# Flamingo block: gate products spread over the quarters, router and sort one iteration sooner, late low parts on GpSimd

## The chip, the cores and the metric

One core of a Trainium2 chip runs the whole block. The metric is the device time of one execution in microseconds, the median of the runs shown. Engines: TensorE (PE), VectorE (DVE), ScalarE (ACT), GpSimd (POOL) and SyncE (SP), which issues nearly all DMAs.

## What is computed

Inputs are 32 sequences of 64 rows with 512 columns, and a context of the same shape. Cut to what matters:

```python
x = x + tanh(g_xattn[0]) * xattn(layernorm(x), ctx, Wq, Wk, Wv, Wo, qw, kw)   # 32 heads, 8 kv heads, head size 128
h = layernorm(x)
ratio = mean|h[:, 19:]| / (mean|h[:, :19]| + 1e-8)        # one number a sequence
scores = softmax(concat([h, ratio]) @ gate_w + gate_b)    # 3 experts
top_val, top_idx = top_k(scores, 2); top_val /= sum(top_val) + 1e-8
moe = sum_i top_val[..., i] * expert[top_idx[:, 0, i]](h) # the experts of a sequence are those of its first row
x = x + tanh(g_ffn[0]) * moe                              # expert: act(h @ w1 + b1) @ w2 + b2; tanh, gelu, silu
```

All products are made in three float32r passes, of a high and a low part of either operand.

## The kernel before, in words

A **cell** is 128 rows (two sequences); there are 16 cells, four to a **quarter**. An **iteration** takes the four cells of a quarter through two kv heads; four iterations make a quarter, 16 in all (0 to 15). An iteration has eight **units**: unit s is cell s % 4 with kv head s // 4. In units 0 to 3 ("long") k and v of a cell are projected as well; units 4 to 7 ("tight") have none of this. The engines run hand-written streams in a fixed order, tied by semaphores: in unit i TensorE projects q(i), turns q(i-1), projects the output of unit i-4, weighs v for i-3, turns the probabilities of i-2 and makes the scores of i-1 (line 1345).

VectorE's order in a unit (function `iteration`, from line 1048): row maxima of i-2 (line 836), normalise of i-2 (841, 843), q sums of i (796, 798), scaling of q(i) (803) after GpSimd's power (514), in long units k and v, the sum into y of i-4 (849), low parts of o (813) and p (808). In the first three quarters each iteration also prepares one cell of the next quarter: layer norm (769, 758 to 766, 774), two sets of transposes, high and low parts (790, 792).

SP loads 20 pieces of weights (256 KB) per iteration into a ring of four slots; piece j waits until GpSimd has made the low part of piece j-4 (lines 372 to 378). ScalarE makes the high part (573), GpSimd the low part (519). x and context rows of the next cell have a buffer each (`xrow`, `crow`, `load_rows`, line 388).

The second half of the block needs, for each row, the dot products with three gate columns, the mean absolute value and the statistics of the new x. In `before` the **gates** of a quarter's four cells are made in one iteration of the last quarter: iterations 12, 13, 14 for the quarters 2, 0, 1 (`GATED`, line 1107), reloaded into y where needed (`load_gated`). At the end of unit 3 VectorE takes four bn_stats (853), the moments and a sum over the gate weights (1115); in units 4 to 7 three dots each (867), on rows that are not normalised, with the shift put right at the end (`g_keep`). The masks that sum over a sequence's rows lie in `cst` from the start.

Iteration 15 runs the **router and sort** of the first 12 cells (`last_unit`, line 1045): strength sums on TensorE in unit 0 (1375), router steps in units 0 to 3, sort steps in units 3 to 5. Each step is a chain of short VectorE instructions (`link`). Then SP loads the sorted tiles of rows (`load_tile`), and VectorE normalises the first (`h_rows`, 1132) in unit 7.

The **tail** works on 18 tiles with two expert steps each (up, activation, down), while the last attention units are still ending. Twelve late weight pieces are split there: low parts of the even ones on GpSimd (564), of the odd ones on VectorE (`late_low`, 1160). Gates, router and sort of the last four cells follow from step 3 on (`later`, line 1249).

## Time and profile before

| | |
|---|---|
| median of 3 runs | 1740.47 us (1739.27 to 1741.79) |
| the profiled execution | 1741.06 us, its span 1739.3 us |
| TensorE busy | 1669.4 us (96%), 8908 matmuls |
| VectorE, ScalarE, GpSimd busy | 1070.0, 877.6, 630.7 us |
| mean granted clock | 0.989 |
| DMA | 121.94 MB, mean 70 GB/s |

The profile is of one execution. Busy time is the time in which an engine ran at least one instruction; a busy share of an engine is a mean over stages, and what a stage is worth is read from the wait that ends last in it. Matmul ends are modelled.

### The profile page before, as it was taken

How to read it: one execution, taken by the hardware profiler on the slowest of the kernel's cores; microseconds unless marked ns; L12 is line 12 of the kernel's file. 1: busy time of each engine (PE TensorE's matmuls, PEld its weight loads, DVE VectorE, ACT ScalarE, POOL GpSimd, SP SyncE). 2: the span in 40 equal slices, each digit the busy share in tenths (PEclk: the TensorE clock that was granted, in tenths of full speed). 3: DMA queues.
4: the chain of work that ended last, by engine and by line, in shares of the span. 5: the costliest groups of instructions: out<-in, count | busy, mean ns of one | idle time of the engine just before them, and what ended most of it. 6: DMA issues, size and time to landing. Idle time of an engine off the chain costs nothing.

```text
span 1739.3 us, 28547 instructions
## 1 busy us (share of the span) xinstructions
PE 1669.4 (96%) x8908; PEld 1419.3 (82%) x8908; DVE 1070.0 (62%) x2155; ACT 877.6 (50%) x2647; POOL 630.7 (36%) x551
## 2 busy tenths in 40 slices
PE   7999999999999999999999999979889898899998
PEld 5888888888888888888888888868778677778886
DVE  5666555655555656555565655566666667687764
ACT  4655545455555554545464545454354544545443
POOL 3444444443435353534343535343342444300000
PEclk9999999999999999999999999989999899999999
DMA  4322212121412121214131313122120222411111
GB/s 134 116 74 61 72 55 78 48 86 43 139 42 90 42 85 39 88 40 142 36 97 36 97 36 103 37 79 78 47 82 28 73 73 68 159 38 44 44 44 31
DMA packets 76742, 121.94 MB, mean 70 GB/s; under 512 B 10368, under 2 KB 27008, under 8 KB 76672
## 3 DMA queue, kind: packets, MB, share of 16 engines
q1 hardware_dynamic: 75664, 120.48, 23.1%
q8 instruction: 36, 0.59, 0.1%
q10 hardware_dynamic: 1008, 0.59, 0.1%
q14 instruction: 34, 0.28, 0.1%
HBM read 112.06 MB, written 8.98 MB: 70 GB/s over the span
## 4 chain that ended last, share of the span: by engine, by line
issue 50%; POOL 26%; PE 14%; DVE 5%; ACT 2%; DMA 1%; POOLq 1%; SPq 0%; DVEq 0%; ACTq 0%
POOL w_lo L519 20%; POOL ssk L514 3%; POOL ssq L514 1%; PE ps_kv L1286 1%; PE ps_kv L1288 1%; PE ps_kv L1287 1%; PE ps_q L1286 1%; PE ps_q L1288 1%; PE ps_q L1287 1%; PE ps_o L1288 1%; PE ps_o L1286 1%; PE ps_o L1287 1%; PE ps_s L1286 1%; PE ps_s L1288 1%; PE ps_s L1287 1%
## 5 line engine op out<-in xcount | busy, mean ns | idle before, releaser
L519 POOL TENSOR_TENSOR w_lo<-raw,w_hi 128x512 fp32r<-128x512 f32 x316 | 404.2, 1305 | 2.7 <-ACT w_hi L573 2.7
L514 POOL TENSOR_TENSOR ssq<-ssq,half 128x4 f32<-128x4 f32 x128 | 129.1, 1008 | 738.0 <-DVE ssq L798 738.0
L610 ACT ACTIVATE work<-ps_s,nmax 128x128 f32<-128x128 f32 x512 | 181.4, 367 | 300.1 <-DVE nmax L836 300.1
L1286 PE MATMUL ps_kv<-w_hi,kvt_hi 128*128 128x512 f32 x640 | 261.2, 408 | 4.7 <-DVE work L818 4.7
L1288 PE MATMUL ps_kv<-w_hi,kvt_lo 128*128 128x512 f32 x640 | 251.8, 393 | 0.0
L1287 PE MATMUL ps_kv<-w_lo,kvt_hi 128*128 128x512 f32 x640 | 250.2, 391 | 0.0
L1286 PE MATMUL ps_y<-w_hi,parts 128*128 128x512 f32 x512 | 209.1, 408 | 0.4 <-DVE parts L813 0.4
L1287 PE MATMUL ps_y<-w_lo,parts 128*128 128x512 f32 x512 | 200.5, 392 | 0.0
L1288 PE MATMUL ps_y<-w_hi,parts 128*128 128x512 f32 x512 | 200.0, 391 | 0.0
L602 ACT ACTIVATE work<-ps_kv 128x128 f32<-128x128 f32 x256 | 67.5, 280 | 236.5 <-PE ps_kv L1288 236.5
L573 ACT ACTIVATE w_hi<-raw 128x512 fp32r<-128x512 f32 x316 | 179.2, 636 | 6.7 <-DMA raw<-in_L_xattn_Wq 3.7
L590 ACT ACTIVATE parts<-ps_o 128x512 fp32r<-128x512 f32 x128 | 76.9, 601 | 174.6 <-PE ps_o L1288 174.3
L1286 PE MATMUL ps_q<-w_hi,kvt_hi 128*128 128x512 f32 x384 | 161.8, 421 | 1.6 <-DVE kvt_lo L784 0.9
L1288 PE MATMUL ps_q<-w_hi,kvt_lo 128*128 128x512 f32 x384 | 153.2, 399 | 0.0
L1287 PE MATMUL ps_q<-w_lo,kvt_hi 128*128 128x512 f32 x384 | 152.5, 397 | 0.0
L1286 PEld LDWEIGHTS ps_kv<-w_hi,kvt_hi 128*128 128x128 f32 x640 | 121.3, 190 | 29.0 <-DVE work L818 7.3
L1288 PEld LDWEIGHTS ps_kv<-w_hi,kvt_lo 128*128 128x128 f32 x640 | 120.7, 189 | 27.4
L1345 PE MATMUL ps_s<-work 128*128 128x128 f32 x1024 | 140.9, 282 | 0.0
L1287 PEld LDWEIGHTS ps_kv<-w_lo,kvt_hi 128*128 128x128 f32 x640 | 121.5, 190 | 22.8
L803 DVE TENSOR_TENSOR work<-ps_q,ssq 128x512 f32<-128x512 f32 x96 | 66.4, 692 | 106.4 <-POOL ssq L514 106.4
L841 DVE RECIPROCAL rinv<-rsum 128x4 f32<-128x4 f32 x128 | 22.8, 178 | 177.1 <-ACT work L610 175.5
L1345 PEld LDWEIGHTS ps_s<-work 128*128 128x128 f32 x1024 | 129.3, 198 | 1.0 <-DVE work L818 1.0
(323 smaller groups left out, 3582.5 us busy)
## 6 DMA issues: line engine op xcount, KB each, us to landing
raw<-in_L_xattn_Wq SPq DMA_DIRECT2D x128, 256.0 KB, 3.1
raw<-in_L_xattn_Wo SPq DMA_DIRECT2D x128, 256.0 KB, 2.7
raw<-in_L_xattn_Wk SPq DMA_DIRECT2D x30, 256.0 KB, 2.9
raw<-in_L_xattn_Wv SPq DMA_DIRECT2D x30, 256.0 KB, 2.9
raw<-in_L_ffn_w SPq DMA_DIRECT2D x24, 256.0 KB, 2.8
x_scratch<-y SPq DMA_DIRECT2D x4, 1024.0 KB, 5.9
y<-x_scratch SPq DMA_DIRECT2D x28, 130.0 KB, 2.5
out<-y SPq DMA_DIRECT2D x28, 128.0 KB, 2.3
```

The source lines that it names most:

```text
L514: pow_ = lambda out, a, n: nc.gpsimd.tensor_tensor(out, a, half[:, 0:n], ALU.pow)
L519: nc.gpsimd.tensor_tensor(piece_home(w_lo, it, j), raw_piece(it, j), as_fp32(piece_home(w_hi, it, j)), ALU.subtract).then_inc(w_lo_set, 1)
L573: nc.scalar.activation(piece_home(w_hi, it, j), raw_piece(it, j), ACT.Copy).then_inc(w_hi_set, 1)
L590: nc.scalar.activation(oT_hi[:, :, :, :], ps_o[:, :].rearrange("p (b g s) -> p g b s", b=NB, g=GRP), ACT.Copy).then_inc(oThi_set, 1)
L602: last = nc.scalar.activation(khat[:, b, hh, :], kv_all[:, 0, b, hh, :], ACT.Square, accum_out=ssk[:, 0, b * 2 + hh:b * 2 + hh + 1])
L610: last = nc.scalar.activation(prob[:, r, :], ps_s[:, r * HD:(r + 1) * HD], ACT.Exp, bias=nmax[:, r:r + 1], accum_out=rsum[:, r:r + 1])
L803: V.tensor_tensor(qhat[:, :, :], q_bank[s].rearrange("p (g d) -> p g d", g=GRP), ssq[:, 2, :].unsqueeze(2).to_broadcast([P, GRP, HD]), ALU ...
L841: V.reciprocal(rinv[:, :], rsum[:, :]).then_inc(inv_set, 1)
L1286: mm(out, a_hi_, b_hi_, start=k == 0, stop=False)
L1287: mm(out, a_hi_, b_lo_, start=False, stop=False)
L1288: last = mm(out, a_lo_, b_hi_, start=False, stop=k == n - 1)
L1345: last = mm(ps_s[:, r * HD:(r + 1) * HD], qT[:, b, g:g + 2, :].rearrange("p g s -> p (g s)"), kT[:, c, b, hh, :], start=True, stop=True)
```

## The change

The gates are now prepared one cell at a time. In iterations 4 to 11 a cell of the quarter before is done in units 3 to 7 ("short": statistics at the end of unit 3, normalising in unit 4, a dot in each of units 5 to 7). In iterations 12 and 13 two cells each of the third quarter are done, one in units 0 to 3 ("long"), one as before in 3 to 7. The dots are taken on the normalised row in `xn`, ScalarE takes the absolute value in place, and GpSimd copies the results. The gate weights are loaded at the end of iteration 0 and stay. x and context share `xrow`; the masks are loaded into it in iteration 14, behind piece 4. The y of a quarter is loaded one or more iterations later (`load_y`). The router runs in units 0 to 4 of iteration 14, the rest of it and the sort in units 0 to 3 of iteration 15, and unit 7 normalises two tiles. Three tiles are loaded behind piece 17. All twelve late low parts are GpSimd's. The late gates use a normalised copy `h` in the ring of raw pieces.

```diff
-        rows4 = sb("rows4", [P, 4 * D])
-        xrow, crow, xn = rows4[:, 0:D], rows4[:, D:2 * D], rows4[:, 3 * D:4 * D]
-        gw_all = rows4[:, 0:NE * D]
+        rows5 = sb("rows5", [P, 5 * D])
+        xrow, xn, gw_all = rows5[:, 0:D], rows5[:, D:2 * D], rows5[:, 2 * D:5 * D]
...
+        masks = xrow[:, 0:3 * P]
+        m_text, m_vis, m_first = (masks[:, i * P:(i + 1) * P] for i in range(3))
...
-            with eng.Fori((QUARTERS - 1) * ITS, NIT - 1) as it:
+            with eng.Fori(GATED, NIT - 2) as it:
                 body(it, QUARTERS - 1)
+            body(NIT - 2, QUARTERS - 1)
             body(NIT - 1, QUARTERS - 1)
+
+        def gated(it, q):
+            if q in (1, 2):
+                return (("short", it - ITS, it - q * ITS),)
+            if q == QUARTERS - 1 and not isinstance(it, int):
+                return tuple((("long", "short")[j], it * 2 - (2 * GATED - 2 * CELLS) + j, it * 2 - 2 * GATED + j) for j in range(2))
+            return ()
...
+            def load_x(it):
+                p = it + CELLS
+                sp.wait_ge(xn_set, p)
+                sp.wait_ge(ctx_t, p)
+                sp.dma_start(xrow, row(x_rows, p)).then_inc(xrow_in, 16)
+            def load_ctx(it):
+                p = it + CELLS
+                sp.wait_ge(xn_set, p + 1)
+                sp.dma_start(xrow, row(c_rows, p)).then_inc(crow_in, 16)
...
+            load_x(1)
+            sp.wait_ge(lat_t, CELLS)
             sp.dma_start(gw_all, gate_w[0:D, :].rearrange("d e -> (d e)").partition_broadcast(P)).then_inc(gw_in, 16)
...
+            for j in range(TURNS):
+                load_piece(NIT - 2, j)
+                if j == CH:
+                    sp.wait_ge(g_kept, 1 + n12)
+                    sp.wait_ge(ctx_t, NIT)
+                    sp.dma_start(masks, consts[:, P:4 * P]).then_inc(s_masks, 16)
+                    sp.dma_start(b1_sb, b1.rearrange("e d -> (e d)").partition_broadcast(P)).then_inc(b1_in, 16)
             for j in range(24):
                 load_piece(NIT - 1, j)
-                if j == CH:
...
+                if j == 8:
+                    sp.wait_ge(r_gate, 1)
+                    sp.dma_start(x2_rows[:, 0:n12, D:ROW], stat[:, :, :]).then_inc(stat_out, 16)
+                if j == 17:
+                    sp.wait_ge(tab_set, 1)
+                    sp.wait_ge(stat_out, 16)
+                    for t in range(3):
+                        load_tile(t)
...
+            def gate_keep(k):
+                pool.wait_ge(g_dot, k * NE + NE)
+                pool.wait_ge(g_abs, k + 1)
+                at = pool.snap(k)
+                nc.gpsimd.tensor_copy(stat[:, bass.ds(at, 1), 0], gate_mean[:, :])
+                nc.gpsimd.tensor_copy(stat[:, bass.ds(at, 1), 1], gate_rstd[:, :])
+                nc.gpsimd.tensor_copy(hg[:, bass.ds(at, 1), :].rearrange("p a e -> p (a e)"), hgt[:, :]).then_inc(g_kept, 1)
...
+                    for where, k, _cell in gated(it, q):
+                        if where == "long" and s == CELLS - 1 or where == "short" and s == UNITS - 1:
+                            gate_keep(k)
+                        if where == "long" and s == 0 or where == "short" and s == CELLS - 1:
+                            gate_power(k)
...
-            for k in range(0, LATE, 2):
+            for k in range(LATE):
...
+            def gate_strength(k):
+                act_e.wait_ge(g_dot, k * NE + NE)
+                nc.scalar.activation(xn, xn, ACT.Abs, accum_out=asum[:, bass.ds(act_e.snap(k), 1)]).then_inc(g_abs, 1)
...
+            def gate_stats(q, k, row, cell):
+                dve.wait_ge(gw_in, 16)
+                dve.wait_ge(y_added, cell + (q * (UNITS * ITS) - CELLS + 1))
+                dve.wait_ge(g_kept, k + 1)
+                V.bn_stats(gate_stat[0][:, 0, :], row).then_inc(g_stats, 1)
+                moments(1, g_stats, g_mom, g_eps, k, gate_stat)
+            def gate_apply(k, row):
+                dve.wait_ge(g_pow, k + 1)
+                V.tensor_scalar(xn, row, gate_mean[:, 0:1], gate_rstd[:, 0:1], ALU.subtract, ALU.mult).then_inc(g_norm, 1)
+            def gate_dot(k, e, junk):
+                if e == 0:
+                    dve.wait_ge(g_norm, k + 1)
+                else:
+                    dve.wait_ge(g_dot, k * NE + e)
+                V.tensor_tensor_reduce(out=junk, in0=xn, in1=gw_sb[:, :, e], scale=1.0, scalar=0.0,
+                                       op0=ALU.mult, op1=ALU.add, accum_out=hgt[:, e:e + 1]).then_inc(g_dot, 1)
...
-            last_unit = {0: (router_logits,), 1: (router_top,), 2: (router_gates,), 3: (row_stats, sort_rank),
-                         4: (sort_slots,), 5: (sort_place, sort_tables)}
+            chain_steps = {(NIT - 2, 0): (router_sums,), (NIT - 2, 1): (router_logits,), (NIT - 2, 3): (router_top,), (NIT - 2, 4): (picked,),
+                           (NIT - 1, 0): (router_gates, row_stats), (NIT - 1, 1): (sort_rank,), (NIT - 1, 2): (sort_slots,),
+                           (NIT - 1, 3): (sort_place, sort_tables)}
...
                     if since(it, s, 2):
                         normalise(i - 2)
+                    for where, k, cell in gated(it, q):
+                        if where == "short" and s == CELLS:
+                            gate_apply(k, gate_row(q, cell))
+                        if where == "short" and s > CELLS:
+                            gate_dot(k, s - CELLS - 1, khat_all)
...
+                        if where == "long" and s == 1:
+                            gate_apply(k, gate_row(q, cell))
+                        if where == "long" and 1 <= s < CELLS:
+                            gate_dot(k, s - 1, xrow)
+                    for step in chain_steps.get((it, s), ()) if isinstance(it, int) else ():
+                        step(0)
...
                     if s < CELLS:
                         scale_k(it, s)
+                    for where, k, cell in gated(it, q):
+                        if where == "long" and s == 0 or where == "short" and s == CELLS - 1:
+                            gate_stats(q, k, gate_row(q, cell), cell)
...
+                    if final and s == UNITS - 1:
+                        h_rows(0)
+                        h_rows(1)
...
+            def late_apply(k):
+                dve.wait_ge(l_pow, 1)
+                dve.wait_ge(stat_out, 16)
+                dve.wait_ge(f_w_lo, LATE)
+                for c in range(CELLS):
+                    V.tensor_scalar(h[:, c, :], y_last[:, c, :], mean[:, c:c + 1], rstd[:, c:c + 1],
+                                    ALU.subtract, ALU.mult).then_inc(l_norm, 1)
...
-                    if final and s == 0:
+                    if last_but_one and s == 0:
                         pe.wait_ge(qT_set, i)
                         strength_sums(0)
```

## Rows read from the trace of the kernel before

**Rows 1.** Slices of the span, page part 2: TensorE in tenths of 43.5 us

```profile
PE   7999999999999999999999999979889898899998
```

**Rows 2.** Iterations 11 to 15: stretch, length; busy PE PEld DVE ACT POOL; clock, DMA, GB/s

```profile
983.06:1071.69 88.63, 88.63 (x490) 76.14 (x489) 51.66 (x103) 46.54 (x152) 37.66 (x34) 1.00 0.22 68
1071.69:1174.24 102.55, 93.24 (x482) 79.29 (x481) 60.73 (x119) 48.35 (x160) 37.38 (x33) 0.95 0.21 62
1174.24:1276.39 102.15, 90.75 (x482) 76.89 (x481) 65.14 (x129) 47.35 (x158) 38.18 (x33) 0.98 0.21 62
1276.39:1380.49 104.10, 92.80 (x481) 78.31 (x481) 66.48 (x131) 49.16 (x163) 40.13 (x35) 0.96 0.20 61
1380.49:1482.44 101.95, 92.97 (x492) 78.24 (x492) 69.43 (x178) 48.67 (x161) 44.76 (x38) 0.97 0.23 68
```

**Rows 3.** Single units: iteration 11 units 2, 7; iteration 12 units 2, 5

```profile
1011.42:1025.79 14.37, 14.37 (x79) 12.29 (x78) 8.27 (x16) 6.42 (x23) 4.53 (x4) 1.00 0.12 36
1063.68:1071.69 8.01, 8.01 (x47) 6.94 (x47) 4.81 (x11) 5.24 (x15) 4.76 (x5) 1.00 0.55 196
1099.09:1113.00 13.91, 13.91 (x77) 11.89 (x75) 7.08 (x15) 6.42 (x23) 4.52 (x4) 1.00 0.13 39
1138.78:1150.96 12.18, 9.14 (x48) 7.70 (x47) 7.18 (x16) 4.30 (x14) 5.46 (x5) 0.92 0.22 66
```

**Rows 4.** TensorE's waits, iterations 12 to 15: total, times, longest

```profile
PE ps_tp L1327 <- DVE work L843: 36.4, 13, 4.6
```

**Rows 5.** Stretch with TensorE at half clock behind a hole, iteration 13

```profile
1252.71:1256.12 3.41, 3.41 (x15) 3.22 (x16) 2.25 (x5) 3.18 (x7) 2.71 (x3) 0.50 0.00 0
```

**Rows 6.** VectorE in time order, end of iteration 7: start, length

```profile
706.79 0.69 DVE L803 TENSOR_TENSOR work<-ps_q,ssq 128x512 f32<-128x512 f32 x1 [1.12 <-POOL ssq L514]
...
708.51 0.69 DVE L813 TENSOR_TENSOR parts<-ps_o,parts 128x512 fp32r<-128x512 f32 x1 [0.44 <-ACT parts L590]
...
712.18 0.69 DVE L843 TENSOR_TENSOR work<-work,rinv 128x512 f32<-128x512 f32 x1
...
718.33 0.68 DVE L769 BATCH_NORM_STATS2 bnst<-rows 128x6 f32<-128x512 f32 x1
...
719.69 0.16 DVE L766 SCALAR_TENSOR_TENSOR vare<-mom 128x1 f32<-128x1 f32 x1
```

**Rows 7.** Single lines of VectorE, ns min/median/max: dot and apply

```profile
L867 DVE CUSTOM_DVE_ANT_0 rows<-y,rows x36: 832/846/1839, 1143.4 to 1385.3; 128x512 f32<-128x512 f32 x36
...
L774 DVE TENSOR_SCALAR rows<-rows,mean,rstd x12: 534/537/546, 74.8 to 997.9; 128x512 f32<-128x512 f32 x12
```

**Rows 8.** TensorE in time order, around the start of iteration 8

```profile
711.78 0.60 PE L1300 MATMUL ps_tq<-cst,work 128*128 128x128 f32 x4
...
715.69 0.60 PE L1327 MATMUL ps_tp<-cst,work 128*128 128x128 f32 x4
...
725.72 0.39 PE L1286 MATMUL ps_y<-w_hi,parts 128*128 128x512 f32 x1
```

**Rows 9.** Two more single lines: VectorE's tail sum, ScalarE's strength

```profile
L1181 DVE TENSOR_TENSOR work<-work x36: 678/682/1691, 1506.3 to 1726.3; 128x512 f32<-128x512 f32 x36
...
L621 ACT ACTIVATE kvt_lo<-y,nmr,rstd x12: 832/837/839, 1150.6 to 1379.7; 128x512 fp32r<-128x512 f32 x12
```

**Rows 10.** GpSimd in time order, around the start of iteration 8

```profile
713.75 1.01 POOL L514 TENSOR_TENSOR ssq<-ssq,half 128x4 f32<-128x4 f32 x1 [3.25 <-DVE ssq L798]
...
722.75 2.54 POOL L519 TENSOR_TENSOR w_lo<-raw,w_hi 128x512 fp32r<-128x512 f32 x2
```

**Rows 11.** SP's queue there: start, time of the issues

```profile
724.06 1.58 SPq L378 DMA_DIRECT2D raw<-in_L_xattn_Wo  x2
```

**Rows 12.** DMA issues: KB each, median us to landing

```profile
raw<-in_L_xattn_Wq SPq DMA_DIRECT2D x128, 256.0 KB, 3.1
```

**Rows 13.** TensorE's waits in the tail

```profile
PE ps_kv L1293 <- DVE work L1132: 5.3, 2, 3.8
...
PE ps_tq L1293 <- DVE work L1181: 1.4, 1, 1.4
```

More of the change, by code:

```diff
@@ L405, in iteration_loads @@
+            def iteration_loads(it, ctx=True, x=True, y_of=None):
                 for j in range(TURNS):
                     load_piece(it, j)
-                    if gated and j == CH:
-                        load_gated(it)
-                if rows:
-                    load_rows(it + 1)
+                    if y_of is not None and j == CH:
+                        load_y(y_of)
+                    if ctx and j == 7:
+                        load_ctx(it)
+                if x:
+                    load_x(it + 1)
@@ L641, in iteration @@
                         high_piece(it, j)
-                    if q == QUARTERS - 1 and not isinstance(it, int):
-                        for c in {5: (0,), 6: (1, 2), 7: (3,)}.get(s, ()):
-                            strength(g_rows, kvt_lo[:, c * D:(c + 1) * D], it - GATED, c, it * CELLS - GATED * CELLS + c)
+                    for where, k, _cell in gated(it, q):
+                        if where == "long" and s == CELLS - 1 or where == "short" and s == UNITS - 1:
+                            gate_strength(k)
                     if s < CELLS:
                         kv_part(it, s)
-                    if isinstance(it, int) and it == NIT - 1 and s == 1:
+                    if isinstance(it, int) and it == NIT - 2 and s == 2:
                         router_exp(0)
@@ L849, in add_y @@
                 V.tensor_tensor(yt, ps_y[:, :], yt, ALU.add).then_inc(y_added, 1)
-            def g_stats_of(rows, count):
-                for c in range(CELLS):
-                    last = V.bn_stats(bnst[:, c, :], rows[:, c, :])
-                last.then_inc(g_stats, 1)
-                moments(CELLS, g_stats, g_mom, g_eps, count)
-            def g_shift(count):
-                dve.wait_ge(g_pow, count + 1)
-                V.scalar_tensor_tensor(nmr[:, :], mean[:, :], -1.0, rstd[:, :], ALU.mult, ALU.mult).then_inc(g_norm, 1)
@@ L1099, in iteration @@
                         scale_k(it, s)
+                    for where, k, cell in gated(it, q):
+                        if where == "long" and s == 0 or where == "short" and s == CELLS - 1:
+                            gate_stats(q, k, gate_row(q, cell), cell)
                     if start and s == 0:
@@ L1241, in dots @@
                     dve.wait_ge(gw_in2, 16)
-                    g_dots(y_last, gw_late_v, junk_d, late, c)
-                return dots
-            def late_keep(k):
-                dve.wait_ge(stat_out, 32)
-                g_keep(late)
-            later = {3: (late_stats,), 5: (late_shift,), 12: (late_keep, router_sums, router_logits), 14: (router_top,),
+                    dve.wait_ge(l_norm, c + 1)
+                    for e in range(NE):
+                        wait(dve, l_dot, c * NE + e)
+                        V.tensor_tensor_reduce(out=junk_d, in0=h[:, c, :], in1=gw_late_v[:, :, e], scale=1.0, scalar=0.0,
+                                               op0=ALU.mult, op1=ALU.add, accum_out=hg[:, c, e:e + 1]).then_inc(l_dot, 1)
+                return dots
+            later = {3: (late_stats,), 5: (late_apply,), 12: (router_sums, router_logits), 14: (router_top,),
                      15: (router_gates,), 17: (picked, row_stats), 18: (sort_rank,), 19: (sort_slots,), 20: (sort_place,),
@@ L1389, in iteration @@
             def iteration(it, q):
-                start, final = (isinstance(it, int) and it == k for k in (0, NIT - 1))
+                start, last_but_one = (isinstance(it, int) and it == k for k in (0, NIT - 2))
                 par, prep, p = q % 2, prep_stage(it, q), it + CELLS
@@ L1531, in _ @@
             turn_h(1)
-            for k in range(2):
-                pe.wait_ge(f_w_lo[k], 2)
+            pe.wait_ge(f_w_lo, 4)
             up(1)
@@ L1544, in _ @@
             pe.wait_ge(exp_set, N)
-            for k in range(2):
-                pe.wait_ge(f_w_lo[k], 4)
+            pe.wait_ge(f_w_lo, 8)
             down(0)
@@ L1583 @@
     for k, (first, cells) in enumerate(SETS):
-        order = first + (np.arange(cells) - CELLS) % cells
-        rows[f"batch{k}"] = 33 + np.concatenate([NB * order + b for b in range(NB)])
+        rows[f"batch{k}"] = 33 + np.concatenate([NB * (first + np.arange(cells)) + b for b in range(NB)])
     rows = np.concatenate([rows[name] for name in ROW_AT])
```

234 lines of the change are left out of this document (83 added, 151 removed).

## The prediction

> **What bounds the kernel now.** I read the slices of the span first, then the span cut by iteration, then by unit, then the waits of TensorE, then VectorE's and GpSimd's lines in time order. All cuts lie at the end of a unit's score matmuls (line 1345).
>
> TensorE's row of slices is full from the second slice to about the 26th, has holes up to the 35th, and is nearly full again [rows 1]. By iteration [rows 2]: iteration 11 takes 88.63 us and TensorE is busy for all of it; iterations 12 to 15 take 102.55, 102.15, 104.10 and 101.95. The floor of those four is lower than 88.63: in the last quarter nothing is prepared for a next one, and a long unit (the first four of an iteration) without that work takes 13.91 instead of 14.37 [rows 3]. Two units of an iteration have it, so the floor is 88.63 - 2 x 0.46 = 87.71. Four iterations are 410.75 us against 4 x 87.71 = 350.84: **59.9 us are lost there**. Iterations 2 to 11 lose nothing.
>
> Where inside: a tight unit (the last four) takes 8.01 us with TensorE full, but 12.18 in iteration 12 [rows 3]. TensorE's waits in these four iterations are 36.4 us at the transposes of the probabilities, for VectorE's normalise (line 843) [rows 4]. The rest follows from that: 3.41 us at a granted clock of 0.50 (1.2 GHz) right after a hole [rows 5], so 1.7 us are lost per such stretch. Twelve dots, four statistics and a sum over the gate weights stand in VectorE's order in these units, ahead of the row maxima and the normalise on which TensorE waits. So VectorE is the bound in the last quarter, TensorE before it.
>
> **The change, part by part.**
>
> 1. *Gates out of the last quarter.* Iterations 12 to 15 lose their dots in bulk, and 14 and 15 have none. At the floor this gives -59.9. What is put back is costed in 2 to 5.
>
> 2. *One cell per iteration in iterations 4 to 11 ("short").* One bn_stats with its moments: from 718.33 to 719.85, 1.5 us, 1.45 net of the 0.08 by which neighbours overlap. One apply, 0.54 (0.46 net). Three dots at 0.85 (0.80 net each) [rows 6, 7]. These 4.3 us fall into the fourth long unit and the four tight ones. VectorE has little idle time it can shift there: in a tight unit 0.44 us before line 813; the 1.12 before line 803 is GpSimd's answer, which moves along [rows 6]. TensorE however consumes late: the normalise of a tight unit ends at 712.87 and its transposes start at 715.69, **2.82 us of slack**; the scaled q of the unit before ends at 707.48 and is turned at 711.78, 4.30 of slack [rows 6, 8]. Now the lag: 1.45 after the statistics; 1.91 after the apply, 1.76 at the next unit's normalise; a dot adds 0.80 and the o_low wait gives back 0.43, so the normalises of the last three tight units come 1.76, 2.13 and 2.50 late, and scale_q 2.56, 2.93 and 3.30. All are below 2.82 and 4.30, so TensorE should not stall, with 0.3 us to spare. The next long unit absorbs the lag (VectorE is busy 7.08 of 13.91 us there [rows 3]). I take 0.1 us per iteration, 8 x 0.1 = 0.8; bounds 0 and, if every dot were as slow as the slowest of before (1.84, [rows 7]), about 2 us each.
> The dots could be slow where GpSimd works: they read two operands in SBUF and so does its low part. The rows show 0.83 to 1.84 for the same dot, and 0.68 to 1.69 for line 1181 [rows 7, 9]. In a tight unit GpSimd is done with its low parts at 710.5 and idles 3.25 us until VectorE's q sum [rows 10]; with both a little late the dot (from 712.87 on) still falls into that hole, so I take 0.85. The Trainium skill ("SBUF — State Buffer", "Who interferes with whom") states that a VectorE instruction with two SBUF inputs and a GpSimd instruction that reads SBUF exclude each other for the whole of the one that is first; by it the dots cost 0.85 in the hole and up to an instruction more outside, which is the first rival below.
> ScalarE's absolute value (one per cell; nearest row the 0.84 us of the one before [rows 9]) and GpSimd's three copies (bounds 0 and 1.01 each, the power of 128x4 [rows 10]) stand behind the last unit's weights on their engines. I cost them at nothing: GpSimd's 3.25 us cover the copies, and the o_low that waits for ScalarE has 0.44 us and a VectorE that is later still. Without that cover they add 1 us of lag per iteration.
>
> 3. *Iterations 12 and 13 do two cells.* The first ("long") goes into long units, with 6.8 us of idle VectorE each. But its keep on GpSimd comes behind the k power of the fourth unit, and the second cell's statistics wait for it: some 1 us more lag (three copies of at most 1.01, partly after the last k is scaled), so normalise goes past 2.82 in two tight units by 0.4. 0.8 each, 1.6 together; bounds 0 and 6.
>
> 4. *Masks.* They no longer lie in SBUF from the start: SP loads them in iteration 14 behind piece 4, and that load waits until GpSimd has done piece 0 of the same iteration. TensorE's strength sums wait for them in the first unit, ahead of its output projection. In iteration 8 the first two low parts run from 722.75 for 2.54, the first ends at 724.03, SP issues the next two loads from 724.06 in 1.58 [rows 10, 11]; masks in place of the second would be issued at about 724.85 and land 3.1 us later (nearest row: 256 KB in 3.1, the masks are 192 KB [rows 12]), at 727.95. TensorE reaches the place at 725.72 [rows 8]. That is 2.2 us. GpSimd's power and low part follow VectorE's q sum, which is 3.30 - 0.43 = 2.9 us late after a short cell in the iteration before: **5.1 us of wait, and 1.7 us of half clock behind it**, 6.8. Bounds: 0 (no lag, a faster transfer) and 8.2 (a lag of 4.30, beyond which TensorE itself would wait, and the half clock). Behind the waiting TensorE stands everything; VectorE waits too, in the router's sums, for the same bank. The b1 load issued with the masks hides as it did one iteration later.
>
> 5. *Router and sort.* The short VectorE steps that stood in the units of iteration 15 (69.43 us of VectorE against 51.66 in iteration 11, 17.8 more [rows 2]) go to eight units of 14 and 15, seven of them long, at most about 5 us in one (estimate: a quarter of 17.8), into 6.8 of idle time. The last (place and tables) may run 2 us over, under 2.82. 0.5; bounds 0 and 5. Two normalised tiles at the end of iteration 15 need tiles loaded behind piece 17; six loads of half a tile fit into two units.
>
> 6. *Tail.* TensorE waits 5.3 us for the first two normalised tiles and 1.4 for an activation sum [rows 13], and one half-clock stretch costs 1.7: 8.4, with small ones some 9.5. The tile waits go with the earlier sort. VectorE loses six low parts and GpSimd takes them at 1.27 [rows 10]: twelve in a row are 15 us, fed by ScalarE's high parts in the order of need, and TensorE wants the last four only at its second down product. I cost that at nothing; without ScalarE's head start four of them, 5 us, would show. What is late next: the softmax of unit 126, now behind two tiles (0.5 us), and the sum before the second down product (1.4 stays). The late set's apply (4 x 0.46) is new on VectorE: 0.5. So 9.5 - 0.5 - 1.4 - 0.5, about -7.0; bounds 0 and -10.
>
> 7. *Start.* Gate weights (768 KB) are issued before iteration 1's pieces: four issues, about 2 us of SP. ScalarE has the room. 0.5; bounds 0 and 2.
>
> **Sum:** -59.9 + 0.8 + 1.6 + 6.8 + 0.5 - 7.0 + 0.5 = -56.7. The profiled execution took 1741.06 (span 1739.3): 1684.4. The median is 0.6 lower: **1684**.
>
> **Rivals.**
> - *Dots meet GpSimd.* At 1.84 instead of 0.85 the lag passes 2.82 from the third tight unit on: about 2 us in each of ten iterations, +20: 1704. For it: 1.84 was seen; against: the 3.25 us hole. 0.10.
> - *Masks arrive in time* (6.8 less): 1677. Against it: piece 0 must be done first. 0.10.
> - *The tail keeps its time:* the tiles land late because pieces and tiles share SP. +7: 1691. 0.10.
> - *Slower:* the slack of 2.82 is already used up when the first dot comes, because the statistics' power on GpSimd answers late behind the k power and the apply waits. Then all of 2.9 us of added lag shows, with two half-clock stretches: 6.3 in each of ten iterations, +63 in place of 2.4: 1745. It decides from about 2.8 us of wait at the apply. Against: GpSimd is at that power 2 us before the apply is due. 0.03.
> - *The change does not reach the cause:* tight units stay at 12 us for another reason; only the tail gains: about 1733. Against: iterations 0 to 11 have the same units without gates at 8.01. 0.03.
>
> **The numbers.** The forecast has 0.64. The range runs from 1672 (no mask wait, tail -10) to 1704 (the first rival, or several terms at their upper bounds). A measurement of this kernel tells about 0.2%, 3.5 us, from no change. Faster 0.96, within 0.2% 0.01, slower 0.03.
>
> **What would show it.** Iterations 4 to 11 at 88.6 to 88.8 and 12, 13 near 88.5; TensorE waiting for the masks, 5 us, in the first unit of iteration 14 and a clock of 0.50 after it; no wait for the normalise (line 843 before) elsewhere; no wait for a normalised tile in the tail. Wrong if iterations 4 to 11 exceed 89.5, if dots last over 1 us in tight units, or if the mask load lands before TensorE is there.

## The result and the profile after

The changed kernel takes **1688.8 us** (median of 4 runs, 1688.26 to 1688.89) against 1740.15 (median of 4, 1739.27 to 1741.79): a ratio of **0.9703** (95% interval 0.9686 to 0.972), 51 us faster. The forecast was 1684, its range 1672 to 1704. The profiled execution took 1688.89 us, its span 1686.5.

TensorE's row of slices, page part 2, which answers to [rows 1]; the holes from the 26th to the 35th slice are gone:

```profile
PE   6999999999999999999999999999999999999998
```

The same cut as [rows 2], at the ends of the score matmuls: iterations 3, 4, 11, 12, 14 and 15, then the tail (iteration 13 is as 12, 88.04). Columns as there (stretch, length; busy PE, PEld, DVE, ACT, POOL; clock, DMA share, GB/s):

```profile
274.94:363.86 88.92, 88.92 (x489) 76.08 (x489) 52.04 (x103) 46.61 (x152) 37.63 (x34) 1.00 0.21 65
363.86:452.78 88.92, 88.92 (x489) 76.09 (x489) 53.51 (x114) 45.58 (x153) 35.41 (x33) 1.00 0.23 73
986.30:1075.22 88.92, 88.92 (x489) 76.10 (x489) 55.65 (x116) 46.28 (x155) 38.64 (x38) 1.00 0.21 62
1075.22:1163.26 88.04, 88.04 (x481) 75.31 (x481) 57.79 (x118) 46.93 (x157) 40.40 (x41) 1.00 0.26 82
...
1251.30:1347.02 95.72, 92.03 (x492) 78.34 (x491) 55.74 (x121) 47.44 (x155) 40.26 (x38) 0.96 0.22 66
1347.02:1435.05 88.03, 88.03 (x483) 75.32 (x482) 64.06 (x136) 48.28 (x156) 42.56 (x37) 1.00 0.29 82
1435.05:1686.49 251.44, 239.57 (x1177) 197.98 (x1174) 176.72 (x350) 120.28 (x190) 18.99 (x15) 0.99 0.22 58
```

Three things are to be seen. From iteration 2 on, TensorE is busy for the whole of every iteration but one, 14. Iteration 4, which now makes a cell's gates (VectorE 53.51 us), is exactly as long as iteration 3, which makes none (52.04): the gates are hidden. And yet iteration 3 takes 88.92 us where iteration 11 took 88.63 [rows 2]: 0.29 us came into an iteration of which the diff changes only where two rows are loaded.

TensorE's waits from iteration 3 to 15 are one line, where [rows 4] had 13 waits of 36.4 us together:

```profile
PE ps_tq L1399 <- issue: 3.7, 1, 3.7
```

The span fell by 1739.26 - 1686.49 = 52.8 us. By the terms of the prediction:

| term | forecast | measured | from |
|---|---|---|---|
| floor of iterations 12 to 15 | -59.9 | -59.9 | 410.75 to 4 x 87.71, taken over from the forecast; what stands above it is in the terms below |
| 4 to 11, one cell each | +0.8 | 0.0 | 4 and 11 as long as 3 |
| 12, 13, two cells each | +1.6 | 0.0 | 88.04, iteration 15 is 88.03 |
| masks, with the clock | +6.8 | +6.6 | unit 0 of iteration 14: 20.60; 13.97 with the masks there in time (first experiment) |
| router and sort | +0.5 | +1.1 | strength sums 0.44 and picks 0.62 on TensorE: 13.97 - 13.53, 9.08 - 8.46 |
| tail | -7.0 | -5.4 | 256.81 to 251.44 |
| start | +0.5 | 0.0 | not resolved: iteration 1 +0.19, iteration 0 +0.40, and iteration 0 differs by up to 2.4 between profiles (experiment 6) |
| 0.29 to 0.32 in each iteration | not seen | +4.8 | 2 x 0.29 + 10 x 0.29 + 4 x 0.32 |
| sum | -56.7 | -52.8 | |

**VectorE** in unit 7 of iteration 7, at its third dot, which answers to [rows 6]. The dot stands behind the normalise, and idle time before the scaled q is still 1.12 us, before the reciprocal 1.57:

```profile
716.30 0.18 DVE L876 RECIPROCAL rinv<-rsum 128x4 f32<-128x4 f32 x1 [1.57 <-ACT work L645]
716.51 0.69 DVE L878 TENSOR_TENSOR work<-work,rinv 128x512 f32<-128x512 f32 x1
717.12 0.86 DVE L907 CUSTOM_DVE_ANT_0 work<-rows 128x512 f32<-128x512 f32 x1
717.91 0.08 DVE L907 DVE_READ_ACCUMULATOR2_ANT hgt<- 128x1 f32 x1
717.91 0.67 DVE L831 TENSOR_REDUCE ssq<-work 128x4 f32<-128x512 f32 x1
...
719.91 0.69 DVE L838 TENSOR_TENSOR work<-ps_kv,ssq 128x512 f32<-128x512 f32 x1 [1.12 <-POOL ssq L535]
```

**TensorE** turns those probabilities at 718.05:

```profile
718.05 0.60 PE L1351 MATMUL ps_tp<-cst,work 128*128 128x128 f32 x4
```

The normalise ends at 717.20, so **0.85 us of slack** are left of 2.82. Reading the same pair in the three units before gives 1.88, 1.31 and 1.09. In iteration 3, which makes no gates, the same four units have 3.30, 2.85, 2.86 and 2.84; the first of these is VectorE's normalise in unit 4 against TensorE's transposes:

```profile
334.26 0.69 DVE L878 TENSOR_TENSOR work<-work,rinv 128x512 f32<-128x512 f32 x1
338.25 0.60 PE L1351 MATMUL ps_tp<-cst,work 128*128 128x128 f32 x4
```

**GpSimd** around there, with the hole that the prediction counted on and the three copies of a kept cell:

```profile
711.58 3.79 POOL L540 TENSOR_TENSOR w_lo<-raw,w_hi 128x512 fp32r<-128x512 f32 x3
718.87 1.01 POOL L535 TENSOR_TENSOR ssq<-ssq,half 128x4 f32<-128x4 f32 x1 [3.51 <-DVE ssq L833]
719.85 3.80 POOL L540 TENSOR_TENSOR w_lo<-raw,w_hi 128x512 fp32r<-128x512 f32 x3
723.60 0.18 POOL L561 COPY stat<-gate_mean 128x1 f32 x1
...
723.83 0.18 POOL L563 COPY hg<-hgt 128x3 f32 x1
```

The dots by form (ns min/median/max); the first group is those of tight units, with `khat` as the place for the unused product, the second those of long units, with `xrow`:

```profile
L907 DVE CUSTOM_DVE_ANT_0 work<-rows x30: 851/863/872, 433.8 to 1248.9; 128x512 f32<-128x512 f32 x30
L907 DVE CUSTOM_DVE_ANT_0 rows<-rows x6: 1309/1322/1831, 1098.2 to 1211.7; 128x512 f32<-128x512 f32 x6
```

**The masks.** SP's queue in unit 0 of iteration 14, then GpSimd, then TensorE:

```profile
1260.41 0.33 SPq L390 DMA_DIRECT2D raw<-in_L_xattn_Wo  x1
1260.84 0.38 SPq L493 DMA_DIRECT2D rows<-consts  x1
...
1258.12 1.01 POOL L535 TENSOR_TENSOR ssq<-ssq,half 128x4 f32<-128x4 f32 x1 [2.33 <-DVE ssq L833]
1259.10 2.51 POOL L540 TENSOR_TENSOR w_lo<-raw,w_hi 128x512 fp32r<-128x512 f32 x2
...
1263.67 0.57 PE L1399 MATMUL ps_tq<-asum,rows 128*128 128x12 f32 x2 [3.69 <-issue]
```

The first of the two low parts ends around 1260.4, SP issues the piece that waited for it and then the masks at 1260.84; TensorE, idle for 3.69 us, goes on at 1263.67, 2.8 us later. Then the granted clock, in two adjoining stretches:

```profile
1262.77:1266.18 3.41, 2.51 (x8) 2.25 (x9) 0.98 (x4) 0.00 (x0) 1.01 (x1) 0.50 0.72 240
1266.18:1269.60 3.42, 3.42 (x9) 2.65 (x9) 0.00 (x0) 0.00 (x0) 0.00 (x0) 0.50 0.23 92
```

TensorE works at 1.2 GHz from 1263.67 to 1269.60, 5.9 us, and loses half of that: 3.0 us. The wait and the clock make 3.7 + 3.0 = 6.7. How much the clock costs is not the same behind every hole: here it fell at 1262.77, while TensorE still waited. In the profile of experiment 2 the wait is as long (3.7 us), TensorE was at work again from 1258.25, the clock fell at 1259.10 and rose 3.41 us later, and the unit takes 19.51 us instead of 20.60.

### The profile page after: what moved, and what is told of

It is laid out like the page before. It is cut to its first block, busy times and chain, and to the rows that moved or that the text cites. A ratio compares the mean times of both kernels' runs of the same rounds, so it can differ in the third digit from the quotient of the medians.

```text
span 1686.5 us, 28554 instructions
## 1 busy us (share of the span) xinstructions
PE 1656.7 (98%) x8908; PEld 1408.9 (84%) x8908; DVE 1071.8 (64%) x2203; ACT 869.6 (52%) x2647; POOL 645.2 (38%) x603
## 4 chain that ended last, share of the span: by engine, by line
PE 89%; DVE 5%; ACT 2%; POOL 1%; issue 1%; DMA 1%; SPq 0%; DVEq 0%; ACTq 0%
PE ps_kv L1310 9%; PE ps_kv L1312 9%; PE ps_kv L1311 9%; PE ps_y L1311 6%; PE ps_y L1312 6%; PE ps_y L1310 6%; PE ps_s L1369 6%; PE ps_q L1310 6%; PE ps_q L1312 6%; PE ps_q L1311 6%; PE ps_tq L1324 3%; PE ps_tp L1351 3%; PE ps_o L1312 3%; PE ps_o L1310 3%; PE ps_o L1311 3%; PE ps_kv L1338 2%
## 5 line engine op out<-in xcount | busy, mean ns | idle before, releaser
L1312 PE MATMUL ps_kv<-w_hi,kvt_lo 128*128 128x512 f32 x640 | 251.4, 393 | 0.0
L1310 PE MATMUL ps_y<-w_hi,parts 128*128 128x512 f32 x512 | 210.1, 410 | 0.6 <-DVE parts L848 0.6
L1312 PE MATMUL ps_y<-w_hi,parts 128*128 128x512 f32 x512 | 203.5, 397 | 0.0
L1369 PE MATMUL ps_s<-work 128*128 128x128 f32 x1024 | 135.2, 275 | 0.0
L1369 PEld LDWEIGHTS ps_s<-work 128*128 128x128 f32 x1024 | 124.4, 192 | 0.0
```

The costliest lines, as they stand in the source:

```text
L1310: mm(out, a_hi_, b_hi_, start=k == 0, stop=False)
L1312: last = mm(out, a_lo_, b_hi_, start=False, stop=k == n - 1)
L1369: last = mm(ps_s[:, r * HD:(r + 1) * HD], qT[:, b, g:g + 2, :].rearrange("p g s -> p (g s)"), kT[:, c, b, hh, :], start=True, stop=True)
```

## The experiments

Each was timed in five rounds beside the kernel before on the same chip, whose medians there were 1740.66 to 1740.92 us. The changed kernel itself was not timed again there; its 1688.8 us stand beside 1740.15, so a difference from it carries some 0.5 to 0.8 us of doubt.

### 1. Masks one iteration sooner

```diff
-            iteration_loads(GATED + 1, ctx=False, x=False)
+            for j in range(TURNS):
+                load_piece(GATED + 1, j)
+                if j == 16:
+                    sp.wait_ge(g_kept, n12)
+                    sp.wait_ge(ctx_t, NIT)
+                    sp.dma_start(masks, consts[:, P:4 * P]).then_inc(s_masks, 16)
             for j in range(TURNS):
                 load_piece(NIT - 2, j)
                 if j == CH:
                     sp.wait_ge(g_kept, 1 + n12)
-                    sp.wait_ge(ctx_t, NIT)
-                    sp.dma_start(masks, consts[:, P:4 * P]).then_inc(s_masks, 16)
```

> Theory: the 4.1 us hole in the first unit of iteration 14 and the half clock behind it exist only because the masks are issued in that iteration. Issued in iteration 13, they are there in time: the unit falls from 20.6 to 13.5 us, the next stretch at clock 0.50 goes, iteration 14 takes 88.0 to 88.6 and the time is 1688.8 - 7.1 = 1681.7 us. Rival: something else that stands ahead of the strength sums (the bank, the absolute values of the last cell) is nearly as late; then a wait of 2 us or more stays in that unit and the time is 1685 us or more.

Measured: 1682.72 us (1681.9 to 1683.54), ratio to before 0.9667 (0.9654 to 0.9681), 6.1 below the changed kernel. Iteration 14 and its first unit:

```profile
1250.83:1339.90 89.07, 89.07 (x491) 76.26 (x491) 56.22 (x121) 47.49 (x155) 40.32 (x38) 1.00 0.22 69
1250.83:1264.80 13.97, 13.97 (x76) 11.90 (x76) 8.86 (x18) 7.20 (x25) 9.02 (x11) 1.00 0.44 150
```

No wait is left and the clock is 1.00: 20.60 - 13.97 = 6.6 us were the masks alone. The bank and the last cell's absolute value are not late behind them. That iteration 14 stays at 89.07, above the expected 88.6, is TensorE's own work for the router: it is busy for all of it, 0.44 us in unit 0 for the strength sums (13.97 against 13.53 in iteration 15) and 0.62 in unit 4 for the picks (9.08 against 8.46).

### 2 to 4. Where the 0.29 us per iteration come from

Nothing waits in iteration 3, and TensorE executes the same matmuls as before (490 records in the window of iteration 11 before, 489 after) in 88.92 instead of 88.63 us. Its time order shows where. In unit 1 of iteration 11 before, the output projection (`project_o`, 12 matmuls into ps_y) starts at 1005.51 and the next product at 1008.26:

```profile
1005.51 0.39 PE L1286 MATMUL ps_y<-w_hi,parts 128*128 128x512 f32 x1
...
1008.26 0.28 PE L1286 MATMUL ps_o<-parts,v_hi 128*128 128x256 f32 x1
```

After, the same unit:

```profile
1008.81 0.39 PE L1310 MATMUL ps_y<-w_hi,parts 128*128 128x512 f32 x1
...
1011.61 0.28 PE L1310 MATMUL ps_o<-parts,v_hi 128*128 128x256 f32 x1
```

2.75 us have become 2.80, in a view rounded to 0.01. Over the whole of iteration 11 the eight output projections, each taken from its start to the start of the next product, make 22.91 us instead of 22.55; no other product's total differs by more than 0.04. The stationary operand of this product are the parts of the outputs, `oT_hi` and `oT_lo`, and these have moved: the change's larger `rows5`, its smaller `cst` and a few small tensors put the values (`v_hi`, `v_lo`) and the parts behind them 480 bytes further per partition, from a multiple of 64 to 32 past one. The traces hold no addresses; this is added up from the sizes that the two kernels declare, each taken up to a multiple of 32 bytes. Three kernels tell address from code:

```diff
 # 2: the changed kernel, 32 bytes; 3: the same with 16 in place of 8, 64 bytes; 4: the kernel before, 32 bytes
+            pad = sb_attention("pad", [P, 8])
             v_hi = sb_attention("v_hi", [P, CELLS, NB, 2, HD])
```

> The changed kernel with 32 bytes of empty SBUF per partition ahead of the values and the probability and output parts; these three then start on a multiple of 64 bytes, as they did in the kernel before (in the changed one they start 32 bytes past one). Theory: the output projection's matmuls, which load their weights from the output parts, are 3.4 ns further apart in the changed kernel because of that address. Then iterations 2 to 11 take 88.63 again instead of 88.92 and the time is 1688.8 - 16 x 0.29 = 1684.2 us. Rival: the 0.29 us come with the gates' code or data (instructions, other traffic in SBUF): iterations stay at 88.92, 1688.8 us.

> The changed kernel with 64 bytes of empty SBUF in the same place: everything behind moves, but stays 32 bytes past a multiple of 64. Theory: only the place within 64 bytes matters, so nothing changes: 88.92 per iteration, 1688.8 us. Rival: any move of these arrays (their distance to the weights, a larger granule than 64 bytes) changes the spacing: an iteration differs from 88.92 by 0.1 us or more and the time by 1.5 us or more.

> The kernel before with 32 bytes of empty SBUF ahead of the same three arrays, which then start 32 bytes past a multiple of 64, as in the changed kernel. Theory: its output projection slows by 3.4 ns per matmul: iterations 2 to 11 take 88.92 instead of 88.63, 12 units in each count, and the time is 1740.2 + 10 x 0.29 = 1743.1 us from these ten, up to 1744.8 us if the last quarter, where TensorE waits anyway, passes it on as well. Rival: the address has nothing to do with it: 88.63 and 1740.2 us.

Iteration 11 of the three, in this order:

```profile
981.72:1070.35 88.63, 88.63 (x489) 76.20 (x489) 55.90 (x116) 46.24 (x155) 38.61 (x38) 1.00 0.21 62
```

```profile
985.28:1074.21 88.93, 88.93 (x489) 76.20 (x489) 55.72 (x116) 46.27 (x155) 38.58 (x38) 1.00 0.21 62
```

```profile
985.29:1074.22 88.93, 88.93 (x489) 76.20 (x489) 51.72 (x103) 46.54 (x152) 37.60 (x34) 1.00 0.22 68
```

With 32 bytes the changed kernel has 88.63, in all of iterations 2 to 11; with 64 it keeps 88.93; and the kernel before, with not one instruction changed, goes from 88.63 to 88.93. The times: 1685.24 (1682.8 to 1685.47), 1688.0 (1687.35 to 1690.39) and 1744.7 us (9 runs, 1743.35 to 1747.19; ratio 1.0023, 1.0013 to 1.0033, that is 2.3 to 5.7 us slower). All three iterations follow the theory, and the kernel before, timed beside 1740.81, loses what it says. Experiment 2's median gains 3.6 us and not 4.6. Its profile does not tell why, for it is of the fastest of the five runs: there the tail is 1.1 us longer (1680.40 - 1427.87 = 252.5, with a longer wait at its first tile, see experiment 6), but iteration 0 is 1.7 and iteration 14 1.4 shorter. The iterations show the effect; the totals only bear it out roughly.

### 5. Only the output parts

```diff
-            parts = sb_attention("parts", [P, 4 * PIECE])
+            parts = sb_attention("parts", [P, 4 * PIECE + 8])
-        oT_hi, oT_lo = (parts[:, i * PIECE:(i + 1) * PIECE].rearrange(... for i in (2, 3))
+        oT_hi, oT_lo = (parts[:, 8 + i * PIECE:8 + (i + 1) * PIECE].rearrange(... for i in (2, 3))
```

> The changed kernel with the 32 bytes between the parts of the probabilities and the parts of the outputs: values and probability parts stay 32 bytes past a multiple of 64, the output parts start on one. Theory: it is the address of the weights that the output projection itself loads; iterations 2 to 11 take 88.63 and the time is 1685 us, as with all three arrays moved. Rival: values or probability parts matter (their reads disturb the projection's): the iterations stay at 88.92, or between, and the time at 1686 to 1689 us.

Measured: 1684.07 us (1682.34 to 1685.83), and iteration 11:

```profile
982.36:1070.96 88.60, 88.60 (x489) 76.10 (x489) 55.82 (x116) 46.27 (x156) 38.62 (x38) 1.00 0.21 62
```

So the whole loss is the address of the operand that the output projection itself loads. Probability parts and values lie 32 bytes off in this kernel and cost nothing.

### 6. The tiles into VectorE's gap

The forecast had both tile waits of [rows 13] go. One of 1.8 us stayed:

```profile
PE ps_kv L1317 <- DVE work L1159: 1.8, 1, 1.8
```

SP's loads of the tiles, then VectorE where TensorE waits, then GpSimd there:

```profile
1414.11 6.89 SPq L439 DMA_DIRECT2D y<-x_scratch  x6
```

```profile
1434.52 0.68 DVE L848 TENSOR_TENSOR parts<-ps_o,parts 128x512 fp32r<-128x512 f32 x1
1435.12 0.68 DVE L843 TENSOR_TENSOR parts<-ps_tp,parts 128x512 fp32r<-128x512 f32 x1
1435.72 2.02 DVE L1159 TENSOR_SCALAR work<-y 128x512 f32<-128x512 f32 x2
```

```profile
1433.25 3.74 POOL L540 TENSOR_TENSOR w_lo<-raw,w_hi 128x512 fp32r<-128x512 f32 x3
```

The loads are all issued at 1421.0 and land in 2.5 us in the median, so the rows were there some 12 us before they are used at 1435.72 (an estimate from the median). The two tiles take 2.02 us together, the first 1.56: the median of this line is 0.54. The edit:

```diff
                     sum_q(i)
+                    if final and s == UNITS - 1:
+                        h_rows(0)
+                        h_rows(1)
...
-                    if final and s == UNITS - 1:
-                        h_rows(0)
-                        h_rows(1)
```

> The two normalised tiles move from the end of iteration 15 into its last unit, behind VectorE's q sum, where VectorE idles 1.1 us for GpSimd's power; the tiles' rows landed some 10 us before. Theory: the 2.1 us that TensorE still waits at the first tile's transpose are VectorE's order (the tile stands last, behind 0.7 us each of three low parts) and a GpSimd low part beside it (1.56 us for a 0.54 us instruction), not the load. The wait goes, and the half microsecond by which unit 126 was late goes too: 1688.8 - 2.0 = 1686.8 us, up to 2.5 less. Rival: in the new place the same instructions meet GpSimd's power or its low part, take 1.5 us each and delay the last scaled q: TensorE waits there instead, 1688 us or more.

Measured: 1686.09 us (1685.6 to 1686.75), 2.7 below the changed kernel, a little beyond the theory's range. The two take 1.00 us in the new place, in a gap from 1431.7 to 1433.15:

```profile
1431.64 0.17 DVE L833 TENSOR_SCALAR ssq<-ssq 128x4 f32<-128x4 f32 x1
1431.72 1.00 DVE L1159 TENSOR_SCALAR work<-y 128x512 f32<-128x512 f32 x2
1433.15 0.69 DVE L838 TENSOR_TENSOR work<-ps_kv,ssq 128x512 f32<-128x512 f32 x1 [0.44 <-POOL ssq L535]
```

The wait for the tile is gone, and the rival with it. The edit takes the tiles out of their place in the order and away from the low part at once; it does not tell the two shares apart. In this profile the tail is 1.4 us shorter (250.02), iteration 0 is 1.1 shorter (95.15 against 96.29) and the unit with the masks 0.4 longer, so by these two profiles the part that belongs to the edit is 1.4, not 2.7. Iteration 0 differs by up to 2.4 us between profiles of kernels with the same start (94.55 to 96.97), so a difference under 2 us between two medians is read from the stretch, not from the total. The tail has a spread of its own: with the same tail code it takes 251.4 to 252.5 us in the changed kernel and experiments 1, 2, 3 and 8, where the first tile's wait is 1.8 to 2.6, and 253.3 in experiment 5, where the wait is 2.6 and 3.41 us at a clock of 0.50 come behind it.

### 7. Odd low parts back on VectorE

Part of the edit; the six stand at their old places, two of them around the last row maximum:

```diff
-            for k in range(LATE):
+            for k in range(0, LATE, 2):
                 pool.wait_ge(f_w_hi, k + 1)
...
+            late_low(1)
             row_max(NUNIT - 1)
+            late_low(3)
             normalise(NUNIT - 1)
```

> The changed kernel with the six odd low parts of the last weights back on VectorE, in their old places. Theory: the earlier router and sort gave the 5.4 us of the tail, and the low parts only moved work between engines that do not set the pace there; each low part is 0.7 us ahead of the last softmax, so 0 to +1.5 us: 1688.8 to 1690.3 us. Rival: VectorE sets the pace at the start of the tail; then the second tile's wait (1.7 us in the kernel before) and the half clock behind it come back: +3 us or more, 1692 us.

Measured: 1690.87 us (1689.39 to 1692.53), 2.1 above the changed kernel. The tail:

```profile
1435.95:1690.57 254.62, 240.48 (x1176) 197.67 (x1174) 181.61 (x356) 120.30 (x190) 11.44 (x9) 0.99 0.21 57
```

254.62 against 251.44 and, before, 256.81. This profile is of the slowest of the five runs, and other tails without the edit take up to 253.3 us, so the low parts are worth 1.3 to 3.2 us of the tail's 5.4; the medians say 2.1. That is more than the theory's nothing to 1.5, and the waits show that low parts on VectorE do cost time. The rival's mechanism is not it either: no second tile wait and no half clock at the start of the tail. What VectorE is late for is the low part of the outputs, and TensorE waits for it twice in the last projections; the changed kernel has 0.6 of it in all:

```profile
PE ps_y L1322 <- DVE parts L848: 2.4, 2, 1.2
```

In the kernel before, with the same low parts on VectorE, that wait is 0.4: it comes up once the tiles no longer hold TensorE. What the low parts would give without the earlier sort was not tried.

### 8. Every dot twice

```diff
-                V.tensor_tensor_reduce(out=junk, in0=xn, in1=gw_sb[:, :, e], ...
+                for n in range(2):
+                    if e or n:
+                        dve.wait_ge(g_dot, k * (2 * NE) + (2 * e + n))
+                    V.tensor_tensor_reduce(out=junk, in0=xn, in1=gw_sb[:, :, e], ...
```

> Every gate dot is computed twice, as if a dot took 1.8 us instead of 0.9, the price of the prediction's first rival. Theory: VectorE's lag is what decides, and in the changed kernel the least slack in a gate iteration is 0.85 us at a transpose of probabilities and 1.5 us at a turned q. The second dots add 0.86 us per tight unit, 1.7 us at the second one and 2.6 us at the third, so TensorE stalls about 1 us per gate iteration, with up to 1.7 us of half clock behind it: 10 to 27 us in all ten iterations, 1699 to 1716 us. Rival: VectorE takes the second dots in idle time as it took most of the first ones (each first dot added only 0.2 to 0.25 us of lag): no iteration grows by more than 0.2 us, 1690 us or less.

Measured: 1706.94 us (1706.02 to 1708.04), 18.1 above the changed kernel. Iteration 7 and its last unit, then iteration 12:

```profile
635.10:725.44 90.34, 89.74 (x489) 75.99 (x489) 58.51 (x123) 46.43 (x154) 38.62 (x37) 1.00 0.21 64
716.25:725.44 9.19, 8.64 (x47) 6.91 (x47) 6.39 (x14) 4.98 (x15) 4.75 (x4) 1.00 0.36 114
...
1086.79:1177.73 90.94, 89.77 (x481) 75.10 (x481) 64.82 (x131) 46.81 (x156) 40.38 (x40) 1.00 0.25 77
```

The lag is what decides, as the theory has it: 1.2 us in iteration 4, 1.4 in each of 5 to 11, 2.9 in 12 and 13, 16.8 in all ten. In iterations 4 to 11 the stall came in unit 7 (9.19 for 8.03), as expected for a lag that grows with each dot, but about half of it at another place than the two named, ahead of the output projection, for VectorE's low part of the outputs:

```profile
PE ps_y L1311 <- DVE parts L848: 7.0, 13, 0.6
```

The rest is spread over that unit's other products, most of it around the turned q, and 0.3 over the next unit; the list of waits does not show it one by one. The clock stays at 1.00 there, so no half-clock stretch was added, and 16.8 is in the lower half of the 10 to 27 expected. In this profile the unit with the masks takes 1.0 us longer too, and its wait grows from 3.7 to 5.1 us, which fits step 4 of the prediction: the lag of the iteration before reaches the masks.

### 9. Three of the edits together

Edits 1, 2 (32 bytes) and 6.

> Masks loaded in iteration 13, the 32 bytes ahead of values and parts, and the tiles in the gap of the last unit, all together. If the three act in different places and do not depend on each other: 1688.8 - 6.6 (iteration 14 from 95.72 to 89.07) - 4.6 (16 x 0.29) - 2.0 = 1675.6 us. Rival: the tail's gain shrinks or grows with the earlier ends (in the kernel with early masks the first tile's wait was 2.5 us, not 2.1): 1674 to 1678 us.

Measured: **1676.11 us** (1675.66 to 1676.59), ratio to before 0.9626 (0.9612 to 0.9639), 12.7 below the changed kernel. Iterations 11 and 14:

```profile
982.49:1071.12 88.63, 88.63 (x489) 76.12 (x489) 55.79 (x116) 46.28 (x155) 38.64 (x38) 1.00 0.19 62
1246.58:1335.38 88.80, 88.80 (x492) 76.29 (x491) 56.36 (x121) 47.62 (x156) 40.45 (x38) 1.00 0.22 69
```

The three add up to within 0.5 us of the expected 1675.6, but the rival's range holds this time as well. The stretches say more: the iterations have all of their gain, iteration 14 is 6.9 us shorter than in the changed kernel, and the tail, at 250.62, is only 0.8 shorter, so the rival's shrinking gain in the tail is not excluded. TensorE is now busy for all of iterations 2 to 15.

## Why the prediction was right, and where it was not

The time was 4.8 us above the forecast, within its range, and the main step held in full. **VectorE was the bound in the last quarter and, from iteration 2 to 15, only there**: with the gates out of it, iterations 12, 13 and 15 lie 0.3 us above the floor, which is the address, and the rival by which the change does not reach the cause falls with these rows. So does the slower one: iterations 4 to 11 lose no time to the gates.

Step by step:

- **Step 2, short cells.** Right in mechanism, and its slack of 2.82 us was used as described; the size was too high. The lag was put at 1.76, 2.13 and 2.50 us for the last three tight normalises; unit by unit against iteration 3 it is 2.85 - 1.31 = 1.54, 1.77 and 1.99. The statistics cost what was said: 3.30 - 1.88 = 1.42 us of lag at the first normalise behind them, for 1.45. The error is in what the wait ahead of the low part of o (line 813 before, 848 after) gives back: the apply added 0.12 and not 0.31, each dot 0.22 and not 0.37. That low part starts 1.16 us behind the sum into y in unit 6 of iteration 3 (355.16 - 354.00) and 0.60 behind it with a dot (704.57 - 703.97), so 0.56 are given back and not 0.43. So 0.85 us are left, not 0.3, and the 0.1 us per iteration is none. Experiment 8 shows that this was a margin and not free time: dots of twice the length cost 18 us. That is about the price of the **first rival** (+20), whose condition did not come true: all 30 dots of short cells took under 0.88 us.
- **Why the dots stayed short** is the hole in GpSimd's work, as argued from [rows 10]. In the trace after, the 30 dots that lie in the hole take 0.85 to 0.87 us; the six of the long units of iterations 12 and 13, which run while GpSimd makes a low part, take 1.31 to 1.83, and the low part beside them takes longer too: at 1109.69 a dot that starts 0.63 us before a low part ends takes 1.32, and the next low part 1.91 instead of 1.28. Their other place for the unused product is not the reason, for the dots of before wrote into `rows` as well and took 0.846 in the median [rows 7]. The rule that the prediction weighed (the Trainium skill, "SBUF — State Buffer", "Who interferes with whom") has it so: a VectorE instruction with two inputs in SBUF and a GpSimd instruction that reads SBUF exclude each other. The trace agrees.
- **Step 3, two cells.** The term was 0.8 us in each of two iterations, for three copies of up to 1.01 us on GpSimd. They took 0.18 each; nothing was lost.
- **Step 4, masks.** The sum was right, 6.8 forecast and 6.6 measured, but by two errors against each other. The wait was 3.7 us, not 5.1: GpSimd's low part starts 0.9 us ahead of TensorE's arrival instead of 3.0 in iteration 8 before, a lag of 2.1 for the 2.9 forecast, and from that start to the end of the wait it takes 4.6 us for 5.2. The half clock took 3.0 us and not 1.7: it was costed as the one stretch of 3.41 us of [rows 5], and here two such stretches adjoin. They do so in the kernel before as well, from 1355.11 to 1361.94, at a hole of 4.6 us in iteration 14, which the rows of the forecast did not show. That piece 0 has to be done first held exactly. The rival that the masks arrive in time falls.
- **Step 5, router and sort.** VectorE's chains hid as said: iteration 15 is as long as 13. The 1.1 us are TensorE's own strength sums and picks, which the floor of 87.71, read from a unit without them, had left out.
- **Step 6, tail.** Forecast -7.0, measured -5.4. The step that failed is "the tile waits go with the earlier sort". The load did come early; but the normalise that TensorE waits for stands last in VectorE's order of iteration 15 and met a low part on GpSimd: 1.8 of the 5.3 us stayed, and experiment 6 removes them by moving the instruction alone. The other half of the step was wrong in the other direction: six low parts fewer on VectorE were given no gain, and experiment 7 puts about 2 us (1.3 to 3.2) to them beside the earlier sort. That the activation's wait of 1.4 us stays was right. The rival by which the tail keeps its time falls; the tiles did not land late.
- **Step 7, start.** No cost can be seen: iteration 1 grew by 0.19 us, which goes with the address (89.54 again in experiment 2), and the 0.40 of iteration 0 are within its spread between profiles.
- **What no step had**: the address, 4.8 us, more than the 3.9 by which the span missed; the errors of the other terms, from -1.6 to +1.6, come to -0.9 together. That they nearly cancel is luck. The step that failed is the one that was not made: the change was read for the instructions, waits and transfers that it moves, not for what its new sizes of tensors move in SBUF. The list of what would show the forecast did its work: it asked for 88.6 to 88.8 in iterations 4 to 11 and got 88.92, and the same figure in iterations 2 and 3, which have no gates, says that it is not the gates.

What stays open: why one half-clock stretch follows some holes and two adjoin behind others, and what the low parts are worth without the earlier sort. Neither was tried.

## What to carry to other kernels

Work that fills one stage beyond its bound can be put into earlier stages for nothing while the lag that it gives the engine stays below the time by which the next engine consumes late; read that slack from two ends in the time order, unit by unit, against the same unit without the work. Past it the loss comes back in every iteration, as in experiment 8. When a change adds or resizes a tensor, compare the pace of the untouched products per iteration: here an operand that had slipped to 32 bytes past a multiple of 64 slowed matmuls that nobody edited, and an empty tensor in front of it put this back. A wait that ends with the right load may be a wait for the right place in an engine's order; look when the data landed before moving the load.

## What the runs showed of the hardware that was not expected

**The address of the stationary operand.** 12 matmuls of 128x512 per output projection whose stationary operand starts 32 bytes past a multiple of 64 take 2.80 us instead of 2.75, or 0.29 / 96 = 3 ns each by the iteration. Every kernel here with that offset takes 88.92 or 88.93 us in iteration 3, every one where the operand starts on a multiple 88.60 to 88.63. The product of probabilities and values, whose parts were 32 bytes off in experiment 5 as well, did not change. How much of an offset matters otherwise was not tried.

**A one-input instruction meets GpSimd too.** The normalise of a tile (one SBUF input and two columns) took 1.56 us beside a low part on GpSimd and 0.54 alone; beside GpSimd's power, in experiment 6, it kept its 0.5 us and the power took 1.23 instead of 1.01. The same form in the gates (line 899) took 0.90 in the two cases beside a low part and 0.54 in the ten others. The Trainium skill ("SBUF — State Buffer", "Who interferes with whom") names such an instruction as one that can take the shared port in a two-port mode. The 1.56 us agree with it; which mode it ran in, no run here shows.
